# First weight sweep of a feed-forward phase: three weight buffers, lower parts on VectorE

## The diff under test

`w32` becomes three buffers, one for each kind of unit, and `w_sum` two. `unpack_scale` waits for the unit three back instead of the one before, and the unpacking runs one unit further ahead: when quad j begins, the gate unit of quad j + 1 is already unpacked. All lower parts of weights (`gate_up_low`, `down_low`) move from GpSimd to VectorE; GpSimd keeps the four sums. The down weights of a quad are finished in the quad itself rather than in the one before. The two instructions that join the nibbles become one. ScalarE's roundings move to earlier places in a quad, and the loads and stores of units follow the new order. The diff, cut to its core:

```diff
-    w32 = plan("w32", [P, 2, 512], F32)
-    w_sum = plan("w_sum", [P, 4, 2, P], F32)
-    plan("x_room", [P, 2048], F32)
+    w_sum = [plan("w_sum_g", [P, 4, 2, P], F32), plan("w_sum_u", [P, 4, 2, P], F32)]
+    w32 = [plan(f"w32_{n}", [P, 2, 512], F32) for n in "gud"]
...
+    def wait_split(eng, k):
+
+        j, u = k // UNITS, k % UNITS
+        if u == 2:
+            eng.wait_ge(d_split, j + 1)
+        else:
+            eng.wait_ge(gu_split, 2 * j + u + 1)
...
             for j in range(QUADS):
                 prep, last = j + 1 < NG, j % NG == NG - 1 and j + 1 < QUADS
                 st = j // NG
+                if prep:
+                    gate_up_high(j + 1, 0)
+                if j < NG:
+                    down_high(j)
                 seed(j, "g")
                 seed(j, "u")
+                if prep:
+                    sums_high(j + 1, 0)
                 take_u2(j, "g")
                 split_high(j - 1, 1, 1)
                 gelu(j, 0, 0)
                 take_u2(j, "u")
                 split_high(j - 1, 0, 1)
                 if prep:
-                    gate_up_high(j + 1, 0)
+                    gate_up_high(j + 1, 1)
+                    sums_high(j + 1, 1)
                 take_u3(j, "g")
                 split_high(j, 0, 0)
                 take_u3(j, "u")
                 gelu(j, 1, 1)
-                if prep:
-                    sums_high(j + 1, 0)
...
             def unpack_bits(k):
 
-                step = k * 5
+                step = k * 4
                 dve.wait_ge(unit_loaded[k % 2], 48 * (k // 2 + 1))
                 if k:
                     dve.wait_ge(w_made, 2 * k)
                 raw = codes[:, k % 2, :]
-                dve.tensor_scalar(bits_a[:, :], raw, 0xF0, 12, ALU.bitwise_and,
-                                  ALU.logical_shift_left).then_inc(bit_step, 1)
+                dve.scalar_tensor_tensor(bits_b[:, :], raw, 12, raw, ALU.logical_shift_left,
+                                         ALU.bitwise_or).then_inc(bit_step, 1)
                 dve.wait_ge(bit_step, step + 1)
-                dve.scalar_tensor_tensor(bits_b[:, :], raw, 0x0F, bits_a[:, :], ALU.bitwise_and,
-                                         ALU.bitwise_or).then_inc(bit_step, 1)
-                dve.wait_ge(bit_step, step + 2)
                 dve.tensor_scalar(bits_a[:, :], bits_b[:, :], 0x00070007, 9, ALU.bitwise_and,
                                   ALU.logical_shift_left).then_inc(bit_step, 1)
                 dve.tensor_scalar(bits_b[:, :], bits_b[:, :], 0x00080008, 12, ALU.bitwise_and,
                                   ALU.logical_shift_left).then_inc(bit_step, 1)
-                dve.wait_ge(bit_step, step + 4)
+                dve.wait_ge(bit_step, step + 3)
                 dve.tensor_tensor(bits_a[:, :], bits_a[:, :], bits_b[:, :], ALU.bitwise_or).then_inc(bit_step, 1)
 
             def unpack_scale(k):
 
-                dve.wait_ge(bit_step, 5 * (k + 1))
-                if k:
-
-                    dve.wait_ge(w_split, k)
+                dve.wait_ge(bit_step, 4 * (k + 1))
+                if k >= UNITS:
+                    wait_split(dve, k - UNITS)
                 value = bits_a[:, :].bitcast(F16).rearrange("p (n e) -> p e n", e=2)
                 for e in range(2):
-                    dve.scalar_tensor_tensor(w32[:, e, :], value[:, e, :], 2.0 ** 14, scale[:, k % 2, :],
+                    dve.scalar_tensor_tensor(w32[k % UNITS][:, e, :], value[:, e, :], 2.0 ** 14, scale[:, k % 2, :],
                                              ALU.mult, ALU.mult).then_inc(w_made, 1)
+
+            def gate_up_low(j, u):
+
+                w, whole = (wg, wu)[u][j % 2], w32[u]
+                dve.wait_ge(w_high, 6 * j + 3 * u + 3)
+                dve.tensor_tensor(w[:, 1, 0:2, :, :], whole[:, :, :].rearrange("p e (c n) -> p e c n", c=2)[:, :, :, 0:P],
+                                  f32(w[:, 0, 0:2, :, :]), ALU.subtract)
+                dve.tensor_tensor(w[:, 1, 2, :, :], whole[:, 1, :].rearrange("p (c n) -> p c n", c=2)[:, :, P:GW],
+                                  f32(w[:, 0, 2, :, :]), ALU.subtract)
+                dve.tensor_tensor(w[:, 1, 3:7, :, :], w_sum[u][:, :, :, :], f32(w[:, 0, 3:7, :, :]),
+                                  ALU.subtract).then_inc(gu_split, 1)
+
+            def down_low(j):
+                dve.wait_ge(d_high, j + 1)
+                dve.tensor_tensor(wd[j % 2][:, 1, :, :], w32[2][:, :, :], f32(wd[j % 2][:, 0, :, :]),
+                                  ALU.subtract).then_inc(d_split, 1)
...
-            unpack_bits(0)
-            unpack_scale(0)
+            def unpack(k):
+                unpack_bits(k)
+                unpack_scale(k)
+
+            unpack(0)
             sum_x(0, x_first)
             x_low(0).then_inc(x_split, 1)
             x_low(2)
+            gate_up_low(0, 0)
+            unpack(1)
             x_low(6)
             x_low(4)
             x_low(1).then_inc(x_split, 1)
+            gate_up_low(0, 1)
             x_low(3).then_inc(x_split, 2)
             x_low(5).then_inc(x_split, 3)
-            unpack_bits(1)
-            unpack_scale(1)
-            unpack_bits(2)
-            unpack_scale(2)
+            unpack(2)
+            unpack(3)
             for j in range(QUADS):
                 prep, last = j + 1 < NG, j % NG == NG - 1 and j + 1 < QUADS
                 st, k = j // NG, UNITS * (j + 1)
                 ends, ended = j and j % NG == 0, j % NG == 1 and j > NG
+                if prep:
+                    unpack(k + 1)
                 add_down(j - 1, 0)
+                if j < NG:
+                    down_low(j)
+                if prep:
+                    gate_up_low(j + 1, 0)
                 times_up(j, 0, 0)
                 if ended:
                     refine(st - 1, 1)
+                add_down(j - 1, 1)
                 if prep:
-                    unpack_bits(k)
-                add_down(j - 1, 1)
+                    unpack_bits(k + 2)
                 add_down(j - 1, 2)
                 if prep:
-                    unpack_scale(k)
+                    unpack_scale(k + 2)
                 make_c22(j, "g")
                 seed_e(j, "g")
                 add_down(j - 1, 3)
                 if ends:
                     statistics(st - 1, 0)
+                if prep:
+                    gate_up_low(j + 1, 1)
                 make_c22(j, "u")
                 seed_e(j, "u")
                 times_up(j, 1, 1)
                 if ends:
                     refine(st - 1, 0)
-                if prep:
-                    unpack_bits(k + 1)
                 add_down(j - 1, 4)
-                if prep:
-                    unpack_scale(k + 1)
                 if last:
                     sum_x(st + 1, x_next)
                 times_up(j, 1, 0)
                 add_down(j - 1, 5)
-                if prep:
-                    unpack_bits(k + 2)
+                if j + 2 < NG:
+                    unpack_bits(k + 3)
                 times_up(j, 0, 1)
-                if prep:
-                    unpack_scale(k + 2)
+                if j + 2 < NG:
+                    unpack_scale(k + 3)
                 add_down(j - 1, 6)
                 add_down(j - 1, 7)
...
             def sum_w(j, u):
 
-                n = 2 * j + u
-                pool.wait_ge(w_made, 2 * (UNITS * j + u + 1))
-                a = w32[:, :, :].rearrange("p e (c m n) -> p e m c n", c=2, m=2)
+                n, k = 2 * j + u, UNITS * j + u
+                pool.wait_ge(w_made, 2 * (k + 1))
+                if j:
+                    pool.wait_ge(gu_split, n - 1)
+                total = w_sum[u]
+                a = w32[k % UNITS][:, :, :].rearrange("p e (c m n) -> p e m c n", c=2, m=2)
                 a11, a12, a21, a22 = a[:, 0, 0], a[:, 1, 0], a[:, 0, 1], a[:, 1, 1]
-                pool.tensor_tensor(w_sum[:, 0, :, :], a21, a22, ALU.add).then_inc(w_summed, 1)
-                pool.tensor_tensor(w_sum[:, 2, :, :], a11, a21, ALU.subtract).then_inc(w_summed, 1)
+                pool.tensor_tensor(total[:, 0, :, :], a21, a22, ALU.add).then_inc(w_summed, 1)
+                pool.tensor_tensor(total[:, 2, :, :], a11, a21, ALU.subtract).then_inc(w_summed, 1)
                 pool.wait_ge(w_summed, 4 * n + 1)
-                pool.tensor_tensor(w_sum[:, 1, :, :], w_sum[:, 0, :, :], a11, ALU.subtract).then_inc(w_summed, 1)
+                pool.tensor_tensor(total[:, 1, :, :], total[:, 0, :, :], a11, ALU.subtract).then_inc(w_summed, 1)
                 pool.wait_ge(w_summed, 4 * n + 3)
-                pool.tensor_tensor(w_sum[:, 3, :, :], a12, w_sum[:, 1, :, :], ALU.subtract).then_inc(w_summed, 1)
-
-            def gate_up_low(j, u):
-
-                w = (wg, wu)[u][j % 2]
-                pool.wait_ge(w_high, 7 * j + 3 * u + 3)
-                pool.tensor_tensor(w[:, 1, 0:2, :, :], w32[:, :, :].rearrange("p e (c n) -> p e c n", c=2)[:, :, :, 0:P],
-                                   f32(w[:, 0, 0:2, :, :]), ALU.subtract)
```

(70 more changed lines are left out.)

## The program it belongs to

```python
def dequant_nvfp4(W_packed, scales, block=BLOCK_SIZE):
    low = W_packed & 15
    high = W_packed >> 4 & 15
    idx = jnp.stack([low, high], axis=-1).reshape(N, -1)
    vals = NVFP4_LUT[idx]
    vals = vals.reshape(N, K // block, block) * scales[:, :, None]
    return vals.reshape(N, K)
...
gate = jnp.einsum('th,nh->tn', xt, Wg)          # 4096 tokens, 512 -> 4096
up = jnp.einsum('th,nh->tn', xt, Wu)
gelu = jnp.tanh(0.7978845608028654 * (gate + 0.044715 * gate ** 3)) * gate * 0.5 + gate * 0.5
inter = gelu * up
out = jnp.einsum('tn,hn->th', inter, Wd)        # 4096 -> 512
...
x = _layernorm(x + attention(x))
x = _layernorm(x + feed_forward(x))
```

## The kernel as it stood

| What | Value |
| --- | --- |
| time, median of 3 | 3085.84 us |
| the profiled execution's own time | 3093.57 us |
| span of the profiled execution | 3091.8 us |
| TensorE matmul busy | 2798.1 us (91%) |
| VectorE busy | 1700.2 us (55%) |
| ScalarE busy | 1256.1 us (41%) |
| GpSimd busy | 1017.6 us (33%) |

### Its profile

How to read it: one execution, slowest core, us unless ns; L and a number is a source line. 1 busy time by engine, 2 the same in 40 slices (tenths; PEclk the granted TensorE clock), 3 DMA queues, 4 the chain that set the end, 5 groups by cost and what they waited for, 6 DMA issues and landing times.

```text
span 3091.8 us, 42087 instructions
## 1 busy us (share of the span) xinstructions
PE 2798.1 (91%) x13314; PEld 2316.3 (75%) x13314; DVE 1700.2 (55%) x3645; ACT 1256.1 (41%) x2934; POOL 1017.6 (33%) x1112
## 2 busy tenths in 40 slices
PE   4999999999955888888889999999999999999997
PEld 3888788878843666666677888877888887788885
DVE  3887788778856667777743333334333334333333
ACT  3877777777743333333332222232222223222221
POOL 1433333334325555555542111132111114111112
PEclk9999999999987999999999999999999999999998
DMA  5566464656535444444445334354434353434341
GB/s 174 151 158 173 140 178 130 180 140 163 151 118 182 162 160 160 159 157 162 153 181 211 153 154 181 126 211 177 153 154 182 125 200 138 196 160 171 136 184 41
DMA packets 140012, 493.45 MB, mean 160 GB/s; under 512 B 11552, under 2 KB 44448, under 8 KB 115232
## 3 DMA queue, kind: packets, MB, share of 16 engines
q1 hardware_dynamic: 139808, 491.11, 46.2%
HBM read 356.84 MB, written 134.22 MB: 159 GB/s over the span
## 4 chain that ended last, share of the span: by engine, by line
PE 50%; DVE 9%; POOL 5%; DMA 3%; issue 2%; ACT 1%; SPq 0%; POOLq 0%; DVEq 0%; ACTq 0%
PE bank L906 17%; PE bank L907 16%; PE bank L908 16%; DVE bits_b L1158 2%; DMA wu<-w_scratch 2%; POOL wu L1321 1%; DVE w L1176 1%; DVE acc L1187 1%; POOL bx_l L1338 1%; DVE bits_a L1155 1%; POOL wu L1317 1%; DVE hid L1206 1%; ACT wu L1009 1%; DVE bits_a L1161 0%; DMA x_next<-x1T_scratch 0%
## 5 line engine op out<-in xcount | busy, mean ns | idle before, releaser
L1333 POOL TENSOR_TENSOR inter_l<-hid,inter_h 128x512 fp32r<-128x512 f32 x256 | 329.5, 1287 | 1194.4 <-ACT inter_h L1009 1194.4
L1187 DVE TENSOR_TENSOR acc<-acc,bank 128x512 f32<-128x512 f32 x512 | 347.9, 685 | 375.0 <-PE bank L908 366.3
L906 PE MATMUL bank<-wd,inter_h 128*128 128x512 f32 x1024 | 412.3, 403 | 62.6 <-DVE acc L1187 52.3
L682 POOL TENSOR_SCALAR probs<-probs,row_inv 128x128 f32<-128x128 f32 (+3 forms) x512 | 263.1, 533 | 537.1 <-DVE row_inv L602 537.1
L906 PE MATMUL bank<-bx_h,wu 128*128 128x512 f32 x896 | 359.9, 402 | 81.1 <-POOL wu L1321 71.7
L1206 DVE TENSOR_TENSOR hid<-hid,bank 128x512 f32<-128x512 f32 x192 | 131.8, 686 | 499.2 <-PE bank L908 462.8
L907 PE MATMUL bank<-wd,inter_h 128*128 128x512 f32 x1024 | 405.8, 396 | 0.0
L908 PE MATMUL bank<-wd,inter_l 128*128 128x512 f32 x1024 | 404.9, 395 | 0.0
L908 PE MATMUL bank<-bx_h,wu 128*128 128x512 f32 x896 | 357.4, 399 | 0.0
L907 PE MATMUL bank<-bx_l,wu 128*128 128x512 f32 x896 | 357.3, 399 | 0.0
L906 PE MATMUL bank<-bx_h,wg 128*128 128x512 f32 x896 | 353.1, 394 | 4.4 <-POOL wg L1321 2.6
(11 more groups left out here) (128 smaller groups left out, 5211.1 us busy)
## 6 DMA issues: line engine op xcount, KB each, us to landing
wg<-w_scratch SPq DMA_DIRECT2D x48, 1792.0 KB, 8.9
wu<-w_scratch SPq DMA_DIRECT2D x48, 1792.0 KB, 12.7
wd<-w_scratch SPq DMA_DIRECT2D x48, 1024.0 KB, 4.9
qk_scratch<-qk_stage SPq DMA_DIRECT2D x64, 512.0 KB, 2.9
q_st<-qk_scratch SPq DMA_DIRECT2D x128, 256.0 KB, 5.0
k_st<-qk_scratch SPq DMA_DIRECT2D x128, 256.0 KB, 7.1
w_scratch<-wg SPq DMA_DIRECT2D x16, 1792.0 KB, 5.9
w_scratch<-wu SPq DMA_DIRECT2D x16, 1792.0 KB, 5.7
```

What stands on the lines that cost most here:

```text
L682: pool.tensor_scalar(p, p, row_inv[:, h % 4, k:k + 1], 1.0, ALU.mult, ALU.mult).then_inc(norm_done, 1)
L906: pe.matmul(out, a(0), b(0), start=start, stop=False, skip_group_check=True)
L1187: dve.tensor_tensor(a, a, d_bank[n % 2][:, :], ALU.add).then_inc(d_added, 1)
L1333: pool.tensor_tensor(inter[1][:, m, t, :], hid[:, 2 * m + t, :], f32(inter[0][:, m, t, :]), ALU.subtract).then_inc(inter_split, 1)
```

## Timing with the edit

New time over old: 0.9597, so faster.

The kernel after takes 2962.66 us (median of four runs, 2960.84 to 2966.00) against 3087.61 us for the kernel before in the same comparison. The ratio is 0.9597, with a 95% interval of 0.9584 to 0.9609: 125 us less. The profiled execution took 2960.84 us, with a span of 2959.0 us.

A forecast was written before the change was run, and what follows sets the result against it. It took VectorE beside TensorE to bound the first sweep after the change: 30.7 to 33.1 us a quad beside 30.8, with waits 33.5. Saving 5.8 us in each of 15 quads, 87 us, gave 3000 us, range 2965 to 3055.

The forecast's parts named there:

- in this sweep alone: First sweep of the feed-forward phase: the change acts only there, 5.8 us less in each of 15 quads, 87 us.
- the start of the sweep stays nearly as it is: Start of the first feed-forward sweep: its time stays nearly unchanged; no size in us was given.
- 2.2 us for nibble instructions: VectorE, each first-sweep quad: the joined nibble step takes away three instructions of 0.75 us, 2.2 us.
- 5.5 to 7.9 us for subtractions: VectorE, each first-sweep quad: the lower parts add 4608 columns, at 1.22 to 1.75 us per 1024.
- With some waits left between two engines so evenly full I expect 33.5 us a quad: First sweep: VectorE at 30.7 to 33.1 us beside TensorE at 30.8 us, with some waits, makes 33.5 us a quad.
- The prediction's cause: First sweep: one buffer chains the units, costing 8.5 us a quad against later sweeps; three buffers cut the chain.
- The other side: First sweep: VectorE's 33 us get 8 us of waits, 41 us a quad, about 3111 us; chance of slower 0.09.

## Afterwards

### Why the prediction was right in its direction and short in its size

The main cause of the 125 us is that the weights of the next quad (256 hidden columns, 132 matmuls) are ready earlier, because the unpacking runs a unit (the gate, up or down weights of a quad) ahead and the steps stand at new places in each engine's order. The last subtraction of the up weights ends 7.3 us before the first matmul that reads them, in place of 0.1 us. With that order, the buffers that it needs and the joined nibble step (one instruction in place of two), but with the lower parts of weights (what the rounded high part leaves) subtracted on GpSimd as before, the up weights were ready 6.1 us ahead and the kernel took 3014.5 us, and 2998.5 us with the up unit's sums ahead of the subtractions on GpSimd: 74 and 89 us of the 125. The joined nibble step alone is worth 15 us in the kernel after (2978.0 us without it). Moving the lower parts to VectorE in the kernel before, and nothing else, left the 0.1 us as it was and gave 29 us; on top of the new order it gave the 36 to 51 us that were left. The new order was not run without the joined step, and its own parts (the unpacking ahead, ScalarE's roundings earlier, the down weights finished in their own quad) were not run one by one, so their shares of the 74 and 89 us are not separated.

The direction was right: in the first sweep TensorE waited for weights and additions, 6.2 us a quad, and ran at a clock of 0.93; now it waits 0.6 us at a clock of 1.00. The gain came in this sweep alone, as the prediction had it; the later sweeps kept their pace. That the start of the sweep stays nearly as it is was not quite so: from the gate sums of the first quad on GpSimd to those of the second it took 47.0 us before and takes 34.3 us now.

The prediction gave VectorE 30.7 to 33.1 us a quad: 27.4 us as before, less 2.2 us for nibble instructions, plus 5.5 to 7.9 us for subtractions. It is busy for 346.56 / 11.27 = 30.7 us, the bottom of that sum, and this was partly luck, for errors of opposite sign met. The joined nibble step is worth 0.9 us a quad and not 2.2: putting the old instructions back made the quad 31.9 us. The subtractions take 8.0 us a quad, a little over the top of their range. But the sum had no term for what they stop doing to VectorE once they leave GpSimd: they no longer stretch its other instructions. An estimate of that from these figures is 27.4 - 0.9 + 8.0 - 30.7 = 3.8 us a quad. The move alone, in the kernel before, shows it directly: VectorE took over 5.9 us of subtractions a quad, and its busy time rose by only 0.6 us, from 27.6 to 28.2 us.

The step that failed is the sentence "With some waits left between two engines so evenly full I expect 33.5 us a quad". The waits in it were priced by no row: they are 0.4 us over the top of the sum and 2.8 us over its bottom. The kernel after has 31.05 us a quad: VectorE is busy for 30.7 us of it and waits for 0.3 us. So 8.2 us were saved in each of 15 quads where 5.8 were forecast, 124 us for 87, and the time fell 2.3 us below the range. The range did not even hold the bottom of the prediction's own sum: 30.7 us a quad without waits would have been 8.6 us less in 15 quads, about 2957 us. Two engines that are evenly full need not wait for each other when what passes between them is ready well ahead, as the up weights are here by 7.3 us; a guess for waits has to come from a row that shows one.

VectorE, not TensorE, sets the new pace, by a little. An instruction more for each unit cost 15 us (2978.0 us); taking three of the four bit instructions away (the high nibble and the signs left out) gave 20 us (2943.0 us), to 29.9 us a quad, where TensorE was busy without a gap at full clock and VectorE waited for it.

The prediction's cause was right only in part. It said that one buffer chained the units and that three cut the chain. Three buffers alone, with the old order, took 3088.2 us against 3088.0: nothing. VectorE's wait of 1.71 us for GpSimd's subtraction went, but the two scalings that could now start under that subtraction took 3.91 us in place of 2.27 and ended at nearly the same time after it. The buffers pay only through the order that they allow.

The other side, VectorE held up by roundings and sums so that a quad takes 41 us, did not come. A form of it was seen where GpSimd did too much in order, with the lower parts put back on it: ScalarE waited 11 us a quad for sums that stood behind subtractions, and a quad took 34.0 us.

### What to carry to other kernels

A buffer more takes a wait away, but it gains only when something is then issued earlier; change the order with it, and look whether the instruction that starts earlier also ends earlier. When two engines come out evenly full, take the fuller one's load as the likeliest time, and add waits only for a hand-over that a row shows to be late. Work moved off one engine can shorten the instructions of another, so price the move by both engines' busy time and not by the moved instructions alone: here 5.9 us of subtractions added 0.6 us to VectorE's busy time.

### What the runs showed of the hardware

VectorE and GpSimd stretch each other's instructions; the prediction had no term for it. The timeline of the kernel after, VectorE's rows and then GpSimd's:

```profile
1175.59 0.68 DVE L1188 TENSOR_TENSOR wg<-w_g,wg 128x512 fp32r<-128x512 f32 x1
1176.19 1.51 DVE L1190 TENSOR_TENSOR wg<-w_g,wg 128x256 fp32r<-128x256 f32 x1
1177.63 1.75 DVE L1192 TENSOR_TENSOR wg<-w_sum_g,wg 128x1024 fp32r<-128x1024 f32 x1
...
1175.64 1.78 POOL L1349 TENSOR_TENSOR inter_l<-hid,inter_h 128x512 fp32r<-128x512 f32 x1 [1.06 <-ACT inter_h L1018]
1177.38 0.92 POOL L1338 TENSOR_TENSOR w_sum_u<-w_u 128x256 f32<-128x256 f32 x1
1178.26 1.72 POOL L1339 TENSOR_TENSOR w_sum_u<-w_u 128x256 f32<-128x256 f32 x1
1179.94 0.74 POOL L1341 TENSOR_TENSOR w_sum_u<-w_sum_u,w_u 128x256 f32<-128x256 f32 x1
```

A subtraction of 256 columns takes 1.51 us and ends only a little after GpSimd's running instruction does (1177.70 and 1177.42 us); the same shape for the up unit takes 0.42 us on average. In turn GpSimd's sum of 256 columns takes 1.72 us beside VectorE's 1024 columns and 0.74 us right after.

The Trainium skill, in "SBUF — State Buffer", section "SBUF: two separate sides", says that the pair of ports which the two engines share "is an exclusive lock, not a bandwidth split": an instruction of VectorE in a mode that uses both of its ports, or one with two inputs in SBUF against one of GpSimd that reads SBUF, shuts the other engine out or is shut out by it, and whichever starts first holds the pair to its end. These rows agree with it, and so do the two scalings that took 3.91 us in place of 2.27 when the first started under GpSimd's subtraction. VectorE's additions `acc<-acc,bank`, which have one input in PSUM, took 0.68 us on average in every kernel here, whatever GpSimd did. In these profiles such a stall shows as busy time of the engine that is held up, not as a wait: 99% busy is not 99% work.
